# Transformer block on one core: V and the maxima's transpose moved in TensorE's order, LN3 statistics and onorm moved in VectorE's

## The edit

TensorE's miscellaneous jobs get a place. The transpose of the maxima (J_M, in bf16) runs in slot 4 behind the transposes of o and ahead of that slot's unit, and no longer at the head of slot 5. The product for V (J_V, float32) runs in slot 7 behind the unit and no longer ahead of it, so that the output projection (J_Y, float32) of slot 8 follows it directly. ScalarE's copies of these two results move with them. On VectorE the statistics of LN3 go from ahead of slot 11's maximum to behind it, directly ahead of their aggregation, and onorm (o times the reciprocal) goes from behind slot 4's maximum to ahead of it. Every instruction stays; only the order changes.

```diff
+AHEAD, FRONT, MIDDLE, END = range(4)
+PLACE = {J_M: AHEAD, J_V: MIDDLE}
+def placed(st, slot, job, place):
+    return st.batch(slot, job) if PLACE.get(job, FRONT) == place else None

 # ScalarE, within a slot
-                    b = st.batch(slot, J_V)
-                    ...                                  # copy of V, ahead of the slot's other jobs
-                    b = st.batch(slot, J_M)
-                    ...                                  # copy of the maxima's rows
                     b = st.batch(slot, T_ORAW)
 ...
+                    b = st.batch(slot + 1, J_M) if slot + 1 < SLOTS else None
+                    if b:
+                        act.wait_ge(m_ps, b.count(1, 1))
+                        if b.has(2):
+                            act.wait_ge(mrows_in[b.two], b.turns_of(2, 32, 2))
+                        copy(mrows[b.two][:, :], m_view(slot + 1)).then_inc(mrows_ready, 1)
                     for n in range(UNITS):
                         b = st.batch(slot, T_EXP + UNIT_SLOT[n])
 ...
+                    b = st.batch(slot, J_V)
+                    ...                                  # copy of V, behind the exponential

 # VectorE, within a slot
-                    b = st.batch(slot, T_LN3_STATS)
-                    if b:
-                        dve.wait_ge(x1_ready, b.count(1, 1))
-                        stats_of(2, b, x1[b.four])
                     for k in (0, 2, 4, 6, 7):
                         b = st.batch(slot, T_TREE + k // 2)
                         if b:
                             tree_level(b, k)
+                    b = st.batch(slot, J_O)
+                    if b:
+                        ...                              # onorm, as below
                     for n in range(UNITS):
                         b = st.batch(slot, T_MAX + UNIT_SLOT[n])
 ...
-                    b = st.batch(slot, J_O)
-                    if b:
-                        dve.wait_ge(rden_ready, b.count(1, 1))
-                        if b.has(2):
-                            dve.wait_ge(oT_ps, b.count(1, -1))
-                        nc.vector.tensor_tensor(onorm ...).then_inc(onorm_ready, 1)
                     b = st.batch(slot, T_LN3_STATS)
                     if b:
+                        dve.wait_ge(x1_ready, b.count(1, 1))
+                        stats_of(2, b, x1[b.four])
                         aggregate(2, b)

 # TensorE
+            def misc_jobs(st, slot, place):
+                bank = misc[slot % MISC_BANKS]
+                if any(placed(st, slot, t, place) for t in MISC_JOBS):
+                    ...                                  # wait until the bank's last job is read, as before
+                b = placed(st, slot, J_XT, place)
+                ...                                      # the eleven jobs, as before
             for st in steps():
                 for slot in range(SLOTS):
-                    ...                                  # the slot's miscellaneous job
+                    misc_jobs(st, slot, FRONT)
+                    if slot + 1 < SLOTS:
+                        misc_jobs(st, slot + 1, AHEAD)
                     for n in range(UNITS):
                         ...                              # the slot's unit
+                    misc_jobs(st, slot, MIDDLE)
                     for j in range(4):
                         ...                              # probabilities times V
+                    misc_jobs(st, slot, END)
```

More of the change, by code:

```diff
@@ L541, in _ @@
                         copy_fused()
-                    b = st.batch(slot, J_V)
-                    if b:
[L544 to L553, removed]
-                    b = st.batch(slot, J_M)
-                    if b:
-                        act.wait_ge(m_ps, b.count(1, 1))
-                        if b.has(2):
-                            act.wait_ge(mrows_in[b.two], b.turns_of(2, 32, 2))
-                        copy(mrows[b.two][:, :], m_view(slot)).then_inc(mrows_ready, 1)
                     b = st.batch(slot, T_ORAW)
@@ L630, in _ @@
                                                  scale=float(DK) ** -0.5).then_inc(exp_done, 1)
+                    b = st.batch(slot, J_V)
+                    if b:
+                        act.wait_ge(v_ps, b.count(1, 1))
+                        if b.has(4):
+                            act.wait_ge(pv_ps, b.count(4, -12))
+                        else:
+                            act.wait_ge(buffers_set, 1)
+                        for ab in range(2):
+                            rows = slice(64 - 64 * ab, 128 - 64 * ab)
+                            last = copy(vaug[b.four][rows, :, :, 16 * ab:16 * ab + DK],
+                                        misc[slot % MISC_BANKS][rows, 0:256].rearrange("p (s h d) -> p s h d", s=STRIPS, d=DK))
+                        last.then_inc(v_ready, 1)
         @block.vector
@@ L745, in _ @@
                             tree_level(b, k)
+                    b = st.batch(slot, J_O)
+                    if b:
+                        dve.wait_ge(rden_ready, b.count(1, 1))
+                        if b.has(2):
+                            dve.wait_ge(oT_ps, b.count(1, -1))
+                        nc.vector.tensor_tensor(onorm[b.two][:, :, :, :].rearrange("p t h d -> p (t h) d"),
+                                                misc[slot % MISC_BANKS][:, :].rearrange("p (h c) -> p h c", c=16)[:, :, 0:DK],
+                                                rden[b.two][:, :, :].broadcast_to([128, 2 * HEADS, DK]),
+                                                ALU.mult).then_inc(onorm_ready, 1)
                     for n in range(UNITS):
@@ L892, in _ @@
                          J_LPT: (lpT_ready, 1, 1), J_RET: (ret_ready, 1, 1)}
+            def misc_jobs(st, slot, place):
+                bank = misc[slot % MISC_BANKS]
+                if any(placed(st, slot, t, place) for t in MISC_JOBS):
+                    for before in range(slot - MISC_BANKS, slot - SLOTS - 1, -MISC_BANKS):
+                        t = next((t for t in MISC_JOBS if (t - before) % SLOTS == 0), None)
+                        b = t and st.batch(before, t)
+                        if b:
+                            read, per, plus = misc_read[t]
+                            pe.wait_ge(read, b.count(per, plus))
+                            break
+                b = placed(st, slot, J_XT, place)
+                if b:
+                    pe.wait_ge(xn_ready, b.count(2, 2))
+                    for t in range(2):
+                        last = nc.tensor.transpose(bank[:, 128 * t:128 * t + 128], xn[b.two][:, t, :], ident[:, :])
+                    last.then_inc(xT_ps, 1)
+                b = placed(st, slot, J_QK, place)
+                if b:
+                    if not b.has(1):
+                        pe.wait_ge(wqkv_copied, 3)
+                    pe.wait_ge(xT_ready, b.count(1, 1))
+                    for j in range(2):
+                        last = mm(bank[:, 256 * j:256 * j + 256], wqk[:, j, :], xT[b.two][:, :], True, True)
+                    last.then_inc(qk_ps, 1)
+                b = placed(st, slot, J_V, place)
+                if b:
+                    pe.wait_ge(xT_ready, b.count(1, 1))
+                    for strip in range(STRIPS):
+                        for ab in range(2):
+                            last = mm(bank[64 - 64 * ab:128 - 64 * ab, STRIP * strip:STRIP * strip + STRIP],
+                                      xT[b.two][:, STRIP * strip:STRIP * strip + STRIP],
+                                      wT[:, W_V, 64 * ab:64 * ab + 64], True, True)
+                    last.then_inc(v_ps, 1)
+                b = placed(st, slot, J_M, place)
+                if b:
+                    pe.wait_ge(m_step, b.count(4, 4))
+                    nc.tensor.transpose(m_view(slot), mparts[b.two][:, :, :].rearrange("p j m -> p (j m)"),
+                                        identb[:, :]).then_inc(m_ps, 1)
+                b = placed(st, slot, J_O, place)
+                if b:
+                    pe.wait_ge(oraw_ready, b.count(1, 1))
+                    for t in range(2):
+                        for half in range(2):
+                            last = nc.tensor.transpose(bank[:, 256 * t + 128 * half:256 * t + 128 * half + 128],
+                                                       oraw[b.two][:, 256 * half + 128 * t:256 * half + 128 * t + 128],
+                                                       ident[:, :])
+                    last.then_inc(o_ps, 1)
+                b = placed(st, slot, J_OT, place)
+                if b:
+                    pe.wait_ge(onorm_ready, b.count(1, 1))
+                    for t in range(2):
+                        last = nc.tensor.transpose(bank[:, 128 * t:128 * t + 128],
+                                                   onorm[b.two][:, t, :, :].rearrange("p h d -> p (h d)"), ident[:, :])
+                    last.then_inc(oT_ps, 1)
+                b = placed(st, slot, J_Y, place)
```

(66 more changed lines are left out.)

## The computation

```python
x = x + _layernorm(attn(_layernorm(x), w_qkv, w_o))           # causal softmax(q k^T / sqrt(8)) v
x = x + _layernorm(ffn(_layernorm(x), Wq, routers, leaf_keys, leaf_values, Wout_w, Wout_b))

# ffn: gate = sigmoid((x Wq^T) routers^T); then level by level, n = 2**level nodes
g = gate[:, n - 1:2 * n - 1]
lp = lp * broadcast(stack([1 - g, g]))                        # 256 leaf probabilities
ret = lp @ leaf_values;  out = ret @ Wout_w^T + Wout_b
```

## Baseline

| | |
|---|---|
| time, median of 3 executions | 511.29 us (511.02 to 514.18) |
| time of the profiled execution | 513.64 us |
| its span | 511.8 us |
| mean granted TensorE clock, share of full speed | 0.971 |
| PE (TensorE matmul) busy | 467.3 us, 91% |
| DVE (VectorE) busy | 418.8 us, 82% |
| ACT (ScalarE) busy | 427.7 us, 84% |
| POOL (GpSimd) busy | 189.1 us, 37% |
| chain that ended last, by engine | PE 73%, DVE 8%, ACT 5%, issue 5% |

### Its profile

One profiled execution on the slowest core, in us unless ns is written; L12 is line 12 of the kernel. 1 busy time (PEld: TensorE's weight loads), 2 busy tenths in 40 slices (PEclk: granted clock), 3 DMA queues, 4 the chain that ended last, 5 costly groups with the idle time before them and its releaser, 6 DMA issues.

```text
span 511.8 us, 23650 instructions
## 1 busy us (share of the span) xinstructions
PE 467.3 (91%) x9075; PEld 326.3 (64%) x9075; DVE 418.8 (82%) x1468; ACT 427.7 (84%) x1226; POOL 189.1 (37%) x414
## 2 busy tenths in 40 slices
PE   3577789999999999999999999999999999999952
PEld 2355456667776676767666767666667666766741
DVE  2676778899989989899989999989999889986332
ACT  2324778999999999999999999999999999988852
POOL 7331022443344433433434334443333434333341
PEclk9996999999999999999999999999999999999975
DMA  2433333333333344233333333343243333320000
GB/s 82 111 96 97 106 102 110 90 110 106 109 110 118 117 118 117 85 117 100 108 103 114 104 111 109 116 118 117 80 126 99 107 109 102 96 63 15 12 11 20
DMA packets 59874, 49.11 MB, mean 96 GB/s; under 512 B 11378, under 2 KB 53618, under 8 KB 59762
## 3 DMA queue, kind: packets, MB, share of 16 engines
q1 hardware_dynamic: 58192, 46.35, 31.0%
q0 software_dynamic: 576, 0.79, 0.7%
q10 hardware_dynamic: 994, 0.46, 0.3%
HBM read 30.02 MB, written 16.78 MB: 91 GB/s over the span
## 4 chain that ended last, share of the span: by engine, by line
PE 73%; DVE 8%; ACT 5%; issue 5%; POOL 3%; SPq 3%; DMA 1%; ACTq 1%; POOLq 0%; DVEq 0%
PE misc L812 25%; PE smax L812 18%; PE pvps L812 13%; PE sexp L812 5%; PE misc L953 2%; PE misc L915 2%; PE misc L945 2%; PE misc L969 2%; POOL rstd L410 2%; SPq L371 1%; SPq L367 1%; PE misc L982 1%; PE misc L983 1%; DMA qs<-spill 1%; POOL x L445 1%
## 5 line engine op out<-in xcount | busy, mean ns | idle before, releaser
L629 ACT ACTIVATE probs<-sexp 128x512 f32<-128x512 f32 x320 | 189.2, 596 | 3.9 <-PE sexp L812 3.4
L812 PE MATMUL smax<-kd,qs 48*64 48x256 bf16 (+3 forms) x2048 | 125.9, 233 | 0.0
L812 PE MATMUL sexp<-qs,kd 51*64 51x256 bf16 (+3 forms) x2048 | 123.2, 230 | 0.0
L757 DVE TENSOR_REDUCE mx<-smax 128x2 f32<-128x512 f32 x128 | 87.5, 686 | 13.7 <-PE smax L812 12.4
L812 PE MATMUL smax<-mask,identb 64*64 64x256 bf16 (+1 forms) x640 | 88.6, 274 | 9.6 <-DVE mx L765 2.8
L812 PE MATMUL pvps<-probs,vaug 128*32 128x256 f32 (+3 forms) x2048 | 96.1, 305 | 0.0
L410 POOL TENSOR_TENSOR rstd<-vare,neghalf 128x2 f32<-128x2 f32 x128 | 89.1, 696 | 10.0
L812 PE MATMUL sexp<-identb,mask 64*64 64x256 bf16 (+1 forms) x640 | 87.5, 269 | 0.5 <-ACT probs L629 0.5
L812 PEld LDWEIGHTS smax<-kd,qs 48*64 48x64 bf16 x2048 | 86.9, 109 | 0.3
L812 PEld LDWEIGHTS sexp<-qs,kd 51*64 51x64 bf16 x2048 | 85.8, 107 | 0.0
L762 DVE TENSOR_REDUCE mx<-smax 128x2 f32<-128x384 f32 x128 | 70.7, 552 | 7.0 <-PE smax L812 7.0
(11 more groups left out here) (111 smaller groups left out, 995.9 us busy)
## 6 DMA issues: line engine op xcount, KB each, us to landing
spill<-parts SPq DMA_DIRECT2D x32, 384.0 KB, 2.9
kd<-spill SPq DMA_DIRECT2D x64, 96.0 KB
qs<-spill SPq DMA_DIRECT2D x60, 96.0 KB
xin<-in_L_attn_x_dram SPq DMA_DIRECT2D x32, 128.0 KB, 2.5
kd<-spill SPq DMA_DIRECT2D x64, 64.0 KB
out_dram<-outb SPq DMA_DIRECT2D x32, 128.0 KB, 2.4
qs<-spill SPq DMA_DIRECT2D x60, 64.0 KB
kd<-spill SPq DMA_DIRECT2D x64, 32.0 KB
```

The source lines that it names most:

```text
L629: nc.scalar.activation(probs[b.two][:, n, :], sexp[n % 2][:, :], ACT.Exp, scale=float(DK) ** -0.5).then_inc(exp_done, 1)
L757: nc.vector.tensor_reduce(mx[b.two][:, first:first + 2, 3], S.rearrange("p (h t) -> p h t", h=2), AX_X, ALU.max).then_inc(max_done, 1)
L812: return nc.tensor.matmul(dst, lhsT, rhs, start=start, stop=stop, skip_group_check=True)
```

## A guess before measuring

TensorE was taken to bound the 13.97 us step, with a TensorE-VectorE loop close behind. Loop: 13.35 + 0.55 + 0.49 - 0.21 = 14.18 us, taken as 14.12; 0.15 us more a step, 5 in all: 516 us, range 502 to 524.

## On the chip

Slower: a run takes 1.9% more time than it did.

The kernel after takes 521.88 us, the kernel before 511.35 us (medians of 6): the change costs 10.5 us. The ratio is 1.0186, 95% interval 1.0147 to 1.0225; it leaves out the two slow executions of the kernel after, 533.55 and 534.16 us, and so is not the quotient of the medians. The first of these two is the profiled one (span 531.8 us), so its rows have to be read with that in mind, and the experiments show what sets it apart. The mean granted TensorE clock was 0.97 in both profiled executions.

The account below looks back on a forecast made before the run.

Parts of the forecast that it names:

- The loop and its length (14.12 us): TensorE and VectorE, slot 7's unit around to slot 5's maximum: 13.35 us before, 14.18 after, taken as 14.12 for overlap.
- The 4.64 us from slot 7's unit to slot 11's: TensorE's stretch of the loop, read from the profile before; V's 0.55 us was to be added to the loop.
- The step before (13.97 us): One product for V to the next in the kernel before, 32 times; the change was to add 0.15 us to each.
- The time in which the pipeline fills: Start of the kernel: the prediction gave no term for it and reckoned only with the 32 steps.
- "TensorE bounds it": TensorE was said to set the step; four fewer gaps between kinds would alone save about 0.6 us a step, 19 in all.
- The wait for x1 (the way to a gain): VectorE ahead of slot 11's maximum: regaining 0.37 us would let TensorE's saving show, 495 us; faster by over 1%: 0.27.

## Review

### Why the prediction was wrong: the direction held, the size was half

The prediction forecast 516 us by a step grown from 13.97 to 14.12 us. Measured were 521.88 us: the direction held, and the time lies within the range, but the loss was 10.5 us where 5 were forecast. Two terms of its sum failed: the step of the kernel before, which it took too long, and the time in which the pipeline fills, which it put at nothing.

**The main cause.** With V behind slot 7's unit and the LN3 statistics behind slot 11's maximum, a loop between TensorE and VectorE sets the step: slot 7's unit, slot 11's unit, slot 11's maximum, slot 5's maximum, slot 7's unit. Without chance waits of the tree it takes 14.04 us in nearly every step, and the kernel before takes 13.67 us. This was seen by holding GpSimd's addition of the output away from the tree's short products in both kernels: 520.31 us with the change and 509.58 us without, 10.7 us apart (the unchanged kernel before took 513.5 us beside either). The two traces, 11.2 us apart, divide it: 7.8 us in the 23 steps from the sixth product for V to the twenty-ninth (323.2 against 315.4 us), and 4.0 us from the first transpose to the sixth product for V, where the pipeline fills (90.4 against 86.4 us). A start 0.6 us longer and an end 1.2 us shorter make up the rest.

**Step by step.**

- *The loop and its length (14.12 us)*: the loop was right, and its length near: 14.04 us without the tree's waits. The terms missed by up to 0.2 us and offset each other. The 4.64 us from slot 7's unit to slot 11's came from a step in which units waited for late maxima; with the addition held, the kernel before takes 4.42 us there in nearly every step. V adds 0.59 us to that, which makes 5.02 us and not 4.64 + 0.55. From slot 11's unit to the end of slot 5's maximum it is 8.97 us against 8.70 us, so the statistics add 0.27 us, as forecast.
- *The step before (13.97 us)*: this is the step that failed. It was one step of the trace. The 23 steps of the kernel before ran from 13.65 to 14.5 us in that execution, with a mean of 13.88, and 13.67 us is what they take where no tree product waits for GpSimd. So the growth was about 0.34 us a step and not 0.15: 7.8 us in the 23 steps, where 0.15 us would have been 3.5. Beside the profiled execution of the kernel before, with the tree's waits in it, the 23 steps grow by only 4.0 us and the fill by 2.8 us; but that execution took 513.64 us, 2.3 us over the median.
- *The time in which the pipeline fills*: the second term that failed, as it is not in the sum and measured 4.0 us. There the maxima are late, and TensorE, which takes its jobs in order, stood 2.19 us at the transpose while slot 4's unit was behind it; before, the unit went first. With the transpose and onorm alone the fill was 2.6 us longer (89.0 against 86.4 us). No run parts these two; that it is the transpose rests on the rows.
- *"TensorE bounds it" and would save 0.6 us a step alone*: wrong in size and in effect. The transpose's new place saved 0.3 us: from the transposes of o to those of onorm TensorE took 2.27 us instead of 2.56. V's new place saved nothing: V, the output projection and slot 7's unit took 1.72 us after and 1.73 us before, and the gap of 0.15 us behind V in the row that the prediction read was a wait for slot 5's maximum. And what sets the step of the kernel before is a loop of ScalarE and TensorE: ScalarE from u (the gates' activation, ahead of the tree) to the copy of xT, 6.85 us without a gap, then TensorE from q and k's product to that of the gates, until u can start again. The 0.3 us lie beside ScalarE's stretch, outside this loop. With only the transpose and onorm changed, the step stayed at 13.68 us, and the kernel took 510.89 us against 509.58 (both with the addition held).
- *The wait for x1 (the way to a gain)*: it is gone, but VectorE now waits 0.77 us for slot 11's scores in its place, so nothing is gained back.
- *Undoing one half*: the prediction added both halves in one loop. With V alone put back the kernel still took 1.0186 times the time of before, and with the statistics alone put back 1.0206 times. The late statistics delay rest (VectorE's reading of q and k's product), and the product with the leaf values waits for its bank: 0.24 us inside ScalarE's loop, 13.92 us a step. V behind its unit alone makes a loop of 13.78 us. Each half is enough to make a loop of its own above 13.67 us.
- *A wait of VectorE for GpSimd*: not in the sum. A tree product (two operands in SBUF) that starts beside GpSimd's addition of the output took 0.73 instead of 0.16 us. In the kernel before this fell into slack in part: holding the addition away brought 0.9906 times the time. In the kernel after the stretch from slot 11's maximum to slot 5's has no slack, and each such wait lengthens the step by 0.57 us, to 14.61. One profiled execution had it in nearly all steps and took 533.55 us. With the addition held, the executions of the kernel after spread over 0.9 us.

**The tree product beside GpSimd's addition.** In both kernels GpSimd's addition kept its 0.73 us, and the tree product begun 0.01 to 0.2 us behind it ended with it. This agrees with the Trainium skill, "SBUF — State Buffer": by its section "Who interferes with whom" a VectorE instruction with two SBUF inputs contends with a GpSimd instruction that reads SBUF, and by its "Summary: rules for kernel authors" the one that comes second blocks until the first is done. The first of these sections also says that a maximum (tensor_reduce) never contends on this chip; the maxima beside the held addition, which read their scores from PSUM, kept their 0.55 us in the trace.

Not settled: with V alone or the statistics alone put back the other timed executions lie 4.6 to 9.6 us above the profiled one, and with both put back 3.4 to 8.0 us. That more of the tree's waits fall into them is argued from their spread, which the held addition removes elsewhere; no trace of such an execution shows it.

### What to carry to other kernels

In a pipeline of several in-order engines find each loop that closes once in a step, write its length from the rows, and compare a change with the shortest and the mean step in the trace and not with one step at hand; a busy engine is not yet the one that sets the step. Work that is moved behind a wait leaves the time of that wait empty, and a job put ahead of others for the steady state can stand in their way while the pipeline fills. Where executions of one kernel spread, look for two engines that meet by chance, and hold one of them: it makes small differences measurable, and here it was a gain by itself (509.58 us, 0.9906 times the time of before).

### What was not expected of the hardware

A change of kind on TensorE (float32, bf16, transposes) does not always cost time. With the transpose of the maxima behind the transposes of o, it and the units of slots 4 and 5 took 0.88 us, and 0.99 us with that transpose between the two units; but V next to the other float32 product saved nothing (1.72 against 1.73 us). And VectorE's wait for GpSimd's addition was nearly all or nothing: 0.15 to 0.17 us or 0.63 to 0.74 us for the same 128x8 product, by whether the addition had begun first, and the phase locked so that it came in nearly every step of one execution.
